# Layer 1, batch 1: rows weighted on ScalarE and added by identity products in PSUM, both normalisations as ScalarE activations

**Profiler page.** How to read it: one execution, slowest core, us unless ns; L and a number is a source line. 1 busy time by engine, 2 the same in 40 slices (tenths; PEclk the granted TensorE clock), 3 DMA queues, 4 the chain that set the end, 5 groups by cost and what they waited for, 6 DMA issues and landing times.

```text
span 623.5 us, 9495 instructions
## 1 busy us (share of the span) xinstructions
PE 562.9 (90%) x3421; PEld 440.6 (71%) x3421; DVE 406.0 (65%) x981; ACT 329.7 (53%) x582; POOL 178.5 (29%) x196
## 2 busy tenths in 40 slices
PE   7899999999998389999386979999999999998997
PEld 3566676666764279999364857787878977896876
DVE  6788799889883514544279868855589556852430
ACT  5766675765766216765044346634475256543451
POOL 6123132552634623666430141014101040001100
PEclk9999999999999589999799989999999999999999
DMA  4485631532300444762311000000000000000000
GB/s 138 161 284 184 245 117 38 184 91 67 94 9 15 136 152 145 254 228 72 94 43 30 6 0 2 0 1 1 2 17 1 0 2 18 0 2 1 17 1 17
DMA packets 31966, 44.69 MB, mean 72 GB/s; under 512 B 4272, under 2 KB 18096, under 8 KB 31664
## 3 DMA queue, kind: packets, MB, share of 16 engines
q1 hardware_dynamic: 29328, 39.05, 19.2%
q0 software_dynamic: 2304, 4.74, 2.1%
q10 hardware_dynamic: 288, 0.30, 0.2%
HBM read 25.16 MB, written 18.91 MB: 71 GB/s over the span
## 4 chain that ended last, share of the span: by engine, by line
PE 69%; DVE 12%; ACT 6%; issue 6%; POOL 4%; DMA 2%; DVEq 0%; SPq 0%; ACTq 0%; POOLq 0%
PE ps L2093 7%; PE ps L1735 5%; PE ps L1751 5%; PE ps L2019 5%; PE ps L2115 5%; PE ps L1763 4%; PE ps L2116 4%; PE ps L2196 4%; PE ps L2192 4%; PE ps L2193 4%; PE ps L2119 4%; DVE pm L1134 3%; PE ps L2109 2%; PE ps L1738 2%; POOL xs_dram L581 1%
## 5 line engine op out<-in xcount | busy, mean ns | idle before, releaser
L1134 DVE TENSOR_REDUCE pm<-ps 128x4 f32<-128x512 f32 x160 | 102.7, 686 | 16.7 <-PE ps L1735 9.4
L724 ACT ACTIVATE PT<-ps 128x384 f32<-128x384 f32 (+1 forms) x192 | 92.2, 527 | 31.7 <-PE ps L1751 28.9
L595 POOL TENSOR_SCALAR_AFFINE_SELECT PT<-PT 128x512 f32<-128x512 f32 x64 | 40.1, 639 | 116.0 <-ACT PT L724 115.9
L1735 PE MATMUL ps<-KP,QS 128*128 128x512 f32 x160 | 67.4, 436 | 1.8 <-ACT VR L704 0.7
L1751 PE MATMUL ps<-QM,KP 128*128 128x512 f32 (+3 forms) x256 | 65.2, 328 | 0.4 <-ACT PT L724 0.4
L1751 PEld LDWEIGHTS ps<-QM,KP 128*128 128x128 f32 x256 | 43.0, 189 | 18.1 <-ACT PT L724 10.2
L634 POOL DMA_INDIRECT ytok_dram<-zero,rowS x40 | 42.4, 1059 | 40.0 <-DVE rowS L1420 29.9
L570 POOL TENSOR_TENSOR rstd<-veps,mhalf 128x4 f32<-128x4 f32 x11 | 12.7, 1154 | 110.3 <-DVE veps L1045 109.1
L1534 DVE TENSOR_TENSOR_SCAN zero<-decay,OG 128x512 f32<-128x512 f32 x32 | 41.7, 1304 | 1.1
L1763 PE MATMUL ps<-PT,V 128*32 128x128 f32 (+3 forms) x512 | 41.5, 439 | 0.0
L935 ACT ACTIVATE hF<-ps,cols 128x512 f32<-128x512 f32 x16 | 11.0, 689 | 55.3 <-PE ps L2196 55.3
(11 more groups left out here) (319 smaller groups left out, 1380.8 us busy)
## 6 DMA issues: line engine op xcount, KB each, us to landing
qk_dram<-HL SPq DMA_DIRECT2D x8, 512.0 KB, 4.0
W<-in_eW SPq DMA_DIRECT2D x16, 256.0 KB, 3.5
QS<-qk_dram SPq DMA_DIRECT2D x15, 256.0 KB, 2.7
KP<-qk_dram SPq DMA_DIRECT2D x60, 64.0 KB
xs_dram<-zero SPq DMA_DIRECT2D x4, 645.0 KB, 3.9
XS<-xs_dram SPq DMA_DIRECT2D x8, 322.5 KB, 3.1
qk_dram<-HL SPq DMA_DIRECT2D x8, 256.0 KB, 4.6
ytok_dram<-zero SPq DMA_DIRECT2D x4, 512.0 KB, 4.7
```

The source lines that it names most:

```text
L595: g.affine_select(out=diag, in_=diag, pattern=[[0, 4], [1, P]], compare_op=ALU.is_ge, fill=0.0, base=0, channel_multiplier=-1).then_inc(se ...
L724: act.activation(PT[:, i, a:z], bank[ROWB + n % KEYB][:, 0:z - a], ACT.Exp, scale=float(DK) ** -0.5).then_inc(exp_done, 1)
L1134: v.tensor_reduce(pm[:, t, k, :], bank[n % ROWB].rearrange("p (i n) -> p i n", n=P), AXX, ALU.max).then_inc(row_free[n % ROWB], 1)
L1735: mm = pe.matmul(to, QS[:, G % 2, t * P:(t + 1) * P], KP[:, G % 3, k, :, :].rearrange("p i n -> p (i n)"), start=True, stop=t != k)
```

**Timings so far.**

- median of 3: 627.11 us (626.76 to 627.77)
- the profiled execution, its own time: 625.26 us
- its span in the profile: 623.5 us
- mean granted clock of TensorE: 0.975
- busy in the span: PE (matmul): 562.9 us, 90%
- PEld (weight load): 440.6 us, 71%
- DVE (VectorE): 406.0 us, 65%
- ACT (ScalarE): 329.7 us, 53%
- POOL (GpSimd): 178.5 us, 29%
- chain that ended last: PE 69%, DVE 12%, ACT 6%, issue 6%, POOL 4%, DMA 2%

**Reference program.**

```python
out = jnp.einsum('te,etd->td', w, y)          # two weights of a token are not zero
x = x + out
# layer 1
x = x + _L1_attn_ref(_layernorm(x), ...)
def _L1_attn_ref(x, ...):
    y = _layernorm(x, ln1_g, ln1_b)           # a norm of what is normalised already
    q, k, v = proj(Wq, bq), proj(Wk, bk), proj(Wv, bv)
    g = sigmoid(y @ Wg + bg)
    state = decay * state + k_t * v_t         # along the 512 tokens
    out_t = g_t * q_t * state * scale
    o = outs @ Wo + bo
    x2 = x + o
    h = _layernorm(x2, ln2_g, ln2_b)
    return x2 + gelu(h @ W1 + b1) @ W2 + b2
x = x + _L1_ffn_ref(_layernorm(x), ...)
```

**Change tried.** For batch 1 alone, the work is given to other engines. ScalarE multiplies each of the eight gathered tiles `G[:, 1, i, :]` by its weight in place, two after each of the slices 0 to 3. TensorE adds the two tiles of each token by two products with the identity (float32, 128x512) into bank 7, after slice 4. VectorE adds that bank to X in one 128x512 addition after slice 4, takes the statistics as before and the negated means `nm1`. GpSimd multiplies them by the two inverse deviations (`nmr1`). ScalarE then writes `xp` after slice 6 and `u` after slice 7 as activations with scale and bias, in place of VectorE. The loads of the weights share three semaphores in place of five, and `h2_w` is loaded at expert 4 in place of 3.

```diff
--- before.py
+++ after.py
@@ -169,6 +169,8 @@
         mv1 = sb("mv1", [P, 4, 2])
         veps1 = sb("veps1", [P, 2, 4])
         rstd1 = sb("rstd1", [P, 2, 4])
+        nm1 = sb("nm1", [P, 4])
+        nmr1 = sb("nmr1", [P, 2, 4])
         xn_rows = sb("xn_rows", [P, TB, ROWN])
         xn = xn_rows[:, :, 0:P]
 
@@ -340,13 +342,13 @@
         rows_in = [sem(f"rows_in{t}") for t in range(TB)]
         batch_in = [None] + [sem(f"batch_in{c}") for c in range(1, NB)]
         eb2_in = sem("eb2_in")
-        whole_in = [sem(f"whole_in{k}") for k in range(5)]
+        whole_in = [sem(f"whole_in{k}") for k in range(3)]
         w_high, w_low = sem("w_high"), sem("w_low")
         nearly_sent = sem("nearly_sent")
         lC = sem("lC")
         v_paced, g_paced = sem("v_paced"), sem("g_paced")
         var_half, rs_half, xp_half, t_half = sem("var_half"), sem("rs_half"), sem("xp_half"), sem("t_half")
-        combined = sem("combined")
+        combined, scaled, summed = sem("combined"), sem("scaled"), sem("summed")
         var1, rs1, u_done, xp_done = sem("var1"), sem("rs1"), sem("u_done"), sem("xp_done")
         varC, rsC, xnC = sem("varC"), sem("rsC"), sem("xnC")
         ubo_done, xb_done, rx_done = sem("ubo_done"), sem("xb_done"), sem("rx_done")
@@ -521,12 +523,12 @@
                     load_weights(x + 2, x % 2)
                 if x == 0:
                     for n in wide[2:4]:
-                        load_whole(n, 3)
+                        load_whole(n, 2)
                 if x == 1:
                     for n in narrow:
                         load_whole(n, 1)
-                if x in (2, 3):
-                    load_whole(square[x - 2], (2, 4)[x - 2])
+                if x in (2, 4):
+                    load_whole(square[x // 2 - 1], x // 2 - 1)
             load_first()
             for b in range(1, NB):
                 load_batch(b)
@@ -670,6 +672,9 @@
             add_bo(0)
             add_b2(0)
             rsqrt1(1)
+            g.wait_ge(rs1, 1)
+            g.tensor_tensor(nmr1[:, :, :], nm1[:, :].rearrange("p (k t) -> p k t", k=1).to_broadcast([P, 2, 4]), rstd1[:, :, :],
+                            ALU.mult).then_inc(rs1, 1)
             low_half(TURNED["a", 1], aT)
             for c in range(NB):
                 if c and c + 1 < NB:
@@ -850,7 +855,7 @@
                 act.activation(high[n][:, :], whole[n][:, :], ACT.Copy).then_inc(w_high, 1)
 
             def split_square(n, h):
-                act.wait_ge(whole_in[(2, 4)[square.index(n)]], 16)
+                act.wait_ge(whole_in[square.index(n)], (48, 64)[square.index(n)])
                 act.activation(high[n][:, 2 * h:2 * h + 2, :], whole[n][:, 2 * h:2 * h + 2, :], ACT.Copy).then_inc(w_high, 1)
 
             def round_weights(x):
@@ -880,7 +885,7 @@
                     round_weights(x + 1)
                 if x in (1, 2):
                     for n in wide[2 * x - 2:2 * x]:
-                        split_flat(n, (0, 3)[x - 1], 2)
+                        split_flat(n, (0, 2)[x - 1], 2)
                 if x == 3:
                     for n in narrow:
                         split_flat(n, 1, len(narrow))
@@ -973,8 +978,29 @@
                            bias=col("ln1_b")).then_inc(t_high, 1)
             act.activation(turned_full[:, 2 * P:4 * P], bank[4][:, 0:2 * P], ACT.Identity, scale=col("ln1_g"),
                            bias=col("ln1_b")).then_inc(t_done, 1)
+            def scale_row(i):
+
+                return act.activation(G[:, 1, i, :], G[:, 1, i, :], ACT.Copy, scale=wts[:, 2 * TB + i:2 * TB + i + 1])
+
+            def second_input(k, dst):
+
+                for t in range(TB):
+                    ins = act.activation(dst[:, t, :], X[:, TB + t, :], ACT.Identity, scale=rstd1[:, k, t:t + 1],
+                                         bias=nmr1[:, k, t:t + 1])
+                return ins
+
             for f in range(LF):
                 vgq(0, f)
+                if f == 0:
+                    act.wait_ge(batch_in[1], 32)
+                if f < 4:
+                    scale_row(2 * f)
+                    scale_row(2 * f + 1).then_inc(scaled, 1)
+                if f == 6:
+                    act.wait_ge(rs1, 2)
+                    second_input(1, xp).then_inc(xp_done, 1)
+            act.wait_ge(ubo_done, 1)
+            second_input(0, u).then_inc(u_done, 1)
             attn_in(1)
             vgq(1, 0)
             vgq(1, 1)
@@ -1512,10 +1538,13 @@
                 return ins
 
             def input_norm(c):
-                input_stats(c, range(TB)).then_inc(var1, 1)
+                ins = input_stats(c, range(TB))
+                if c == 1:
+                    ins = v.tensor_scalar(nm1[:, :], mv1[:, :, 0], -1.0, None, ALU.mult)
+                ins.then_inc(var1, 1)
 
             def input_turned(c):
-                v.wait_ge(rs1, c)
+                v.wait_ge(rs1, c + 1)
                 input_apply(c, 1, xp).then_inc(xp_done, 1)
 
             def input_kept(c):
@@ -1627,14 +1656,13 @@
 
             for f in range(4):
                 attend(0, f)
-            combine(1, 0)
             attend(0, 4)
-            combine(1, 1)
+            v.wait_ge(summed, 1)
+            v.tensor_tensor(X[:, TB:2 * TB, :], tiles(bank[7]), X[:, TB:2 * TB, :], ALU.add).then_inc(combined, 1)
+            v.wait_ge(combined, 2)
             input_norm(1)
             attend(0, 5)
-            input_turned(1)
             attend(0, 6)
-            input_kept(1)
             attend(0, 7)
             residual(0)
             attend_state(1, 0)
@@ -2216,6 +2244,12 @@
             mm.then_inc(t_full, 1)
             for f in range(LF):
                 project1(0, f)
+                if f == 4:
+                    pe.wait_ge(scaled, 4)
+                    for k in range(TOPK):
+                        mm = pe.matmul(bank[7], ident, G[:, 1, :, :].rearrange("p (t k) n -> p k t n", k=TOPK)[:, k],
+                                       start=(k == 0), stop=(k == TOPK - 1))
+                    mm.then_inc(summed, 1)
             turn_input(1)
             out_rows(0)
             project1(1, 0)
```

**Forecast.** VectorE was taken to bound batch 0's eight steps in layer 1. Additions out (2.5 us), additions in (0.8) and one normalisation out (1.0) gave 2.7 to 2.8 us: 627.1 - 2.8 = 624.3 us, range 622.2 to 626.3.

**Effect.** New time over old: 0.996, so close to no change.

| | before | after |
|---|---|---|
| median, same chip | 626.18 us (624.16 to 627.89, 11 executions) | 623.70 us (621.91 to 626.48, 11 executions) |
| ratio | | 0.996, 95% interval 0.9941 to 0.9978 |
| profiled execution, its own time | 625.26 us | 622.87 us |
| span | 623.5 us | 621.1 us |
| DVE busy | 406.0 us | 401.4 us |

The kernel became 2.5 us faster (0.4%; by the interval 1.4 to 3.7 us), and lies clear of no change. The forecast set out from 627.11 us, a median of three; over eleven executions the same kernel has 626.18 us, so the forecast's own start lay 0.9 us high.

What follows compares the result with a forecast made beforehand.

Steps and rivals of the forecast that it cites:

- the stretch in which it placed the gain: Layer 1, batch 0's eight steps, up to the product of step 6: forecast to end 2.7 to 2.8 us earlier.
- Two weighted additions of 1.26 us out, one addition of 0.69 and a negation of 0.1 us in: VectorE, batch 0's steps in layer 1: 2.5 us taken out and 0.8 us added.
- The first normalisation: VectorE, before step 7 of batch 0 in layer 1: four tiles of 1.11 us removed, some 1.0 us net of overlap.
- The second normalisation gains nothing: Beside layer 1's output projection, after the step 6 product: another 1.0 us off VectorE, but no gain in time.
- The identity products, 1.8 us, fit in idle time: TensorE in 336 to 341 us: two products, 1.8 us, fit into about 2 us of idle time.
- ScalarE has the room: ScalarE, busy 2.05 of 5 us: weights eight tiles in gaps; normalised tiles end about 346.4, turn due at 346.5.
- the bound of 2.3 us: ScalarE, before the turn of batch 1: four normalised tiles take at most 4 x 0.57 us.
- Everything behind moves with it: From the turn of batch 1 on: turn and projection start 2.8 us earlier, last as long, and the rest moves along.
- The strongest way to a slower kernel: Output projection: half at 1.2 GHz returns 3.6 us and some waits, 628.5 us; chance of a slower kernel 0.06.

**Why the prediction was right.**

The changed kernel was forecast at 624.3 us, 2.8 us faster, and took 623.70 us, 2.5 us faster than the kernel before on the same chip (626.18 us; by the interval 1.4 to 3.7 us). That the two totals lie within 0.6 us is in part luck: the forecast started from a median of three, 627.1 us, and the start of layer 1 alone scatters by 2.8 us between profiles. What bears the forecast out is the stretch in which it placed the gain.

**The main cause** is VectorE time taken out ahead of the turn of batch 1 (TensorE transposing that batch's input). In the eight slices of batch 0, TensorE can write the K projection of a slice only when VectorE has read the one before, and TensorE's waits ahead of a K product end in the trace with VectorE's K product of the slice before. From the first K product of layer 1 to the turn of batch 1 the kernel took 28.69 us before and 25.86 us after, 2.83 us less. With the sums alone moved (rows weighted on ScalarE, added by identity products, one VectorE addition) it took 26.81 us there and was 0.24% faster (ratio 0.9976, 0.9959 to 0.9993). The step from there to the whole change, one normalisation less on VectorE ahead of the turn, is the other 0.95 us. That second part is read from two single profiles; the intervals of the two ratios overlap. With only the load order of the weights changed the ratio was 0.9999 (0.9981 to 1.0017), so the loads are not the main cause, though a share of a few tenths is not excluded.

Point by point:

- *Two weighted additions of 1.26 us out, one addition of 0.69 and a negation of 0.1 us in: 1.7 to 1.8 us.* In the new profile the addition took 0.68 us, the negation 0.16 us with most of it overlapped, and K of slice 5 came 1.80 us nearer to the first K product (19.41 in place of 21.21 us). The Trainium skill, "VectorE: DVE Perf Modes", in its section on the TRN2 errata, says that many small tiles pay a fixed latency each where a large tile pays it once, and gives 691 ns for an fp32 addition of two tensors with 512 elements. The trace agrees in direction and size, 0.68 us for one of 512 against 1.26 us for four of 128, though the operations are not the same: the one addition reads an operand from PSUM, and the four multiply by a weight as well.
- *The first normalisation: 1.0 us.* K of slice 6 to the first K product went from 25.54 to 22.71 us, 1.03 us more than had been gained at slice 5.
- *The second normalisation gains nothing, since it stood beside the output projection, which fills TensorE for 7.16 us.* With that normalisation alone put back on VectorE the stretch to the turn was 25.85 us and that to the end of the output projection 33.45 us, against 25.86 and 33.45 with the whole change. Its median, 625.12 us, was 1.4 us above that of the whole change, with overlapping intervals, so the times themselves do not settle this step.
- *The identity products, 1.8 us, fit in idle time.* The trace shows 1.88 us for them, and K of slice 5 starting 15.72 us after the first K product in both kernels: they took the place of a wait of 1.59 us.
- *ScalarE has the room.* Four normalised tiles took 1.64 us, less than the bound of 2.3 us, and `xp` was ready at 344.85 us, 1.0 us ahead of the turn at 345.84 us. ScalarE was not the last of the two engines that the turn waited for.
- *Everything behind moves with it* held as far as batch 3 and not to the end. Measured from the first K product, the gain was 2.84 us at batch 1's first K product and 2.83 us at that of batch 3, but 2.31 us at the last K product and 1.70 us at the end of the span (302.82 against 301.12 us). Of the 1.1 us lost, 0.5 go among the slices of batch 3: from its first K product to its last it took 50.7 us in the four profiles built on the kernel before and 51.2 us in the six built on the changed one, whichever part was put back (counted from the last K product of batch 2, 70.3 and 70.6 us, since in the six the first K product of batch 3 comes 0.3 us sooner). So a loss of 0.3 to 0.5 us comes with something that the six share; what it is stays open. The other 0.6 us lie behind the last K product, and are scatter: that part took 69.69 us (the profile before) to 70.81 us in the four, and 69.97 to 71.56 us in the six.
- *The strongest way to a slower kernel, a second fall of the granted clock on the output projection,* did not happen: the output projection took 7.16 us in both profiles, at a clock of 1.00. Behind it the clock in 361 to 371 us was 0.83 in the new profile and 0.88 in the old one. But a fall of the clock does live in this stage, ahead of the turn.

**What the prediction did not see** is that the two halves of the change are not independent. Before the change TensorE waited 3.28 us ahead of the K product of slice 6, since the second weighted addition and the statistics stand there on VectorE. Five of the ten profiles have a wait of 3.3 us there (the kernel before, the normalisations moved alone, the load order changed alone, and two with products after slice 4 whose result nothing uses); in three of them the granted clock fell behind it (normalisations alone, load order alone, and the kernel before with products after slice 4), down to 0.52 in 341 to 346 us with the normalisations moved alone. None of the five profiles with a wait of 1.5 to 1.6 us shows a fall there. Three against none is a lean and no proof that the long wait is what brings the fall.

What a fall costs depends on who is last. In the kernel before, TensorE waits another 1.28 us for VectorE ahead of K of slice 7, and that wait takes up the first part of the delay: the stretch was 28.69 us without a fall, and 28.68 and 29.70 us in the two profiles of its layer 1 that have one. In the one with 29.70 us TensorE had itself become the last: VectorE's K product had ended at 347.12 us, and TensorE came to K of slice 7 at 348.34 us. With the normalisations on ScalarE the wait ahead of K of slice 7 is only 0.28 us where the clock holds, and the fall costs 2.1 us (29.83 against 27.72 us): VectorE had made the K product 2.2 us before the slowed TensorE came to K of slice 7 (345.48 against 347.72 us), and the chain of waits from 342.23 us to the turn is TensorE's own products. So behind a full fall both kernels took about the same, 29.70 and 29.83 us, and the 1.0 us taken from VectorE was worth nothing. With the normalisations alone on ScalarE the kernel took 626.84 us, not faster than before (ratio 1.0019, 0.9997 to 1.004), though 1.0 us of VectorE work was gone. With two products of the identity with itself, whose result nothing uses, placed inside the wait ahead of K of slice 6, the stretch was 27.74 us at a clock of 1.00, and the time 625.15 us, ratio 0.9995 (0.9977 to 1.0013) on another chip; the intervals of the two ratios overlap, so that the fall explains the missing gain is shown in the stretches and not in the times. In the whole change the sums shorten the wait from 3.28 to 1.58 us, and in its profile the second half kept its 1.0 us. The same products put into the wait of the kernel before gained nothing (626.70 us, ratio 1.0013, 0.9993 to 1.0032), so in these stretches the clock is a condition of the gain and not the gain.

The Trainium skill, "TensorE: Matmul & The Clock Gate", in its section "HAM oscillation — how this bites in real kernels", describes a TensorE that falls back to its low clock over waits and starts the next products cold. The traces agree where the clock fell: products of 512 columns stood 0.43 us apart behind the wait and 0.23 us apart otherwise, the two levels of 1.2 and 2.4 GHz. But only three of the five profiles with the wait of 3.3 us show the fall, and with one profile of each kernel, how often it happens in each stays open.

**What to carry to other kernels.**

Price an offload at the last wait that it shortens, and stop counting where another engine is already full: of the two normalisations, equal in work, one was worth 1.0 us in the stretch ahead of the turn and the other nothing up to the end of the output projection. Before taking work from an engine that TensorE waits for, look at the longest TensorE wait in that stage: a fall of the clock behind it is hidden as far as the other engine is late, and becomes the new limit once it is not. When parts of a change are tested alone, do not count on them to add up, and read stretches from the traces for sizes under a microsecond.

**What the runs showed of the hardware.**

- A TensorE wait of 3.3 us was followed by products at 1.2 GHz in three of five profiles; one of 1.5 to 1.6 us at the same place in none of five. Filling the wait of 1.6 us ahead of it with 1.88 us of products did not prevent the fall in one profile of two; filling the long wait itself gave a clock of 1.00 in both profiles with it.
- ScalarE normalised four 128x128 float32 tiles from SBUF in 1.64 us, and weighted two in 0.68 us; VectorE took 1.11 us for four.
- With TensorE free of waits in the last slices of batch 3, its products of 512 columns stood 0.227 us apart in the four kernels built on the one before (24 in 5.43 to 5.45 us) and 0.229 us in the six built on the changed one (24 in 5.49 to 5.50 us), at the same clock. The cause is not shown.
- The part ahead of layer 1, which differs between the ten kernels in the order of the weight loads only, ended anywhere between 319.29 and 322.11 us: a spread as large as the whole gain, which is why the spans alone tell little here.
